# Two score rings of a four-layer graph kernel: alternating PSUM bank sets in layer 3, two products over 128 rows in layer 4

## The edit

In the third layer, `scores_l2` writes tile t to `SC` or `TP` by the parity of t, `top`, `exp_l2` and `mask` read there, and `turn_l2` puts the transposes of a tile over that tile's own scores. The waits follow: `scores_l2(t)` waits for the mask of tile t-2 in place of the exponentials of t-1, and `turn_l2` loses its wait for the mask. In the fourth layer, the zero columns of the weights are filled with second copies of W1 W2 and W3, so rows 64 to 127 of query and key repeat rows 0 to 63. POOL puts the query's high part in rows 0 to 63 of one tile `AQ` and its low part in rows 64 to 127, and two products per chunk, with the high and with the low key, take the place of three. The sum now also holds low x low. POOL gets two waits for its own work.

```diff
-            AQH = sb("aq_hi", [P, 2, P], F32R, scope)
-            AQL = sb("aq_lo", [P, 2, P], F32R, scope)
+            AQ = sb("aq_hi_lo", [P, 2, P], F32R, scope)
+            sb("aq_hold", [P, 2, P], F32, scope)
...
             def q_a(s0):
-                return stage_q(s0, 1, TQH, TQL, lambda b: AQH[:, b:b + 1, :], lambda b: AQL[:, b:b + 1, :])
+                def step(t, b):
+                    wait(pool, scored, s0 + t - 1)
+                    pool.tensor_copy(AQ[0:64, b:b + 1, :], TQH[0:64, 0:1, cols(t)])
+                    pool.tensor_copy(AQ[64:P, b:b + 1, :], TQL[64:P, 0:1, cols(t)]).then_inc(q_staged, 1)
+                return step
...
                 pipeline(pool, (0, q_a(SCO[name])))
+                pool.wait_ge(q_staged, SCO[name] + NT)
                 if name == "A0":
...
+                    pool.wait_ge(x_beta, 1)
...
-                    act.activation(expt[b][:, 0:N], SC[:, 0:N], ACT.Exp, bias=nmax[:, bass.ds(t, 1)],
+                    act.activation(expt[b][:, 0:N], [SC, TP][b][:, 0:N], ACT.Exp, bias=nmax[:, bass.ds(t, 1)],
...
-            def scores_l2(s0):
+            def scores_l2(s0, m0):
                 def step(t, b):
                     wait(pe, q_staged, s0 + t + 1)
-                    wait(pe, exped, s0 + t)
+                    wait(pe, masked, m0 + t - 1)
...
-                                ins = pe.matmul(SC[:, c:c + n], q[:, b, k, :], k2[:, KB + k, c:c + n],
+                                ins = pe.matmul([SC, TP][b][:, c:c + n], q[:, b, k, :], k2[:, KB + k, c:c + n],
...
-            def turn_l2(s0, m0):
+            def turn_l2(s0):
                 def step(t, b):
                     wait(pe, exped, s0 + t + 1)
-                    wait(pe, masked, m0 + t)
                     for j in range(NT):
-                        ins = pe.transpose(TP[:, j * P:(j + 1) * P], expt[b][:, j * P:(j + 1) * P], ident[:, :])
+                        ins = pe.transpose([SC, TP][b][:, j * P:(j + 1) * P], expt[b][:, j * P:(j + 1) * P], ident[:, :])
...
                     for c, n in CHUNKS:
-                        for m, (q, k2) in enumerate([(AQH, TQH), (AQL, TQH), (AQH, TQL)]):
-                            ins = pe.matmul([SC, TP][b][:, c:c + n], q[:, b, :], k2[:, 1, c:c + n], start=(m == 0),
-                                            stop=(m == 2))
+                        pe.matmul([SC, TP][b][:, c:c + n], AQ[:, b, :], TQH[:, 1, c:c + n], start=True, stop=False)
+                        ins = pe.matmul([SC, TP][b][:, c:c + n], AQ[:, b, :], TQL[:, 1, c:c + n], start=False,
+                                        stop=True)
...
-                    dve.tensor_reduce(one(nmax, t), SC[:, 0:N], AX.X, ALU.max, negate=True).then_inc(maxed, 1)
+                    dve.tensor_reduce(one(nmax, t), [SC, TP][b][:, 0:N], AX.X, ALU.max, negate=True).then_inc(maxed, 1)
...
-                    dve.tensor_tensor(strip, TPS, AT[:, :, cols(t)], ALU.mult).then_inc(masked, 1)
+                    dve.tensor_tensor(strip, turned_a[b], AT[:, :, cols(t)], ALU.mult).then_inc(masked, 1)
...
-            dve.memset(raw[:, :, 64:128], 0.0)
-            dve.memset(raw[:, :, 192:256], 0.0).then_inc(raw_ready, 1)
+            dve.tensor_copy(raw[:, :, 64:128], W12[:, :, :])
+            dve.tensor_copy(raw[:, :, 192:256], raw[:, :, 128:192]).then_inc(raw_ready, 1)
```

More of the change, by code:

```diff
@@ L894, in _ @@
                 pe.wait_ge(proj_hi, PJ[name] + NT)
-                pipeline(pe, (0, scores_l2(SCO[name])), (1, turn_l2(SCO[name], MSK[name])), (2, gather(name, one)))
+                pipeline(pe, (0, scores_l2(SCO[name], MSK[name])), (1, turn_l2(SCO[name])), (2, gather(name, one)))
             def gather_s(t):
```

## The computation

```
proj = x @ W;  Wh, Ws = split(proj)
scores = Wh @ Ws.T                      # 1354 x 1354, inner size 256
a = softmax(scores) * adj
x = leaky_relu(a @ Wh + x)
```

```
Q = X @ W1;  K = X @ W3
logits = Q @ W2 @ K.T                   # inner size 64
A = softmax(logits kept where the sorted mass before them is below 0.9)
X = A @ X
```

## Baseline

| | |
|---|---|
| median of 3 runs | 1182.63 us (1181.18 to 1183.73) |
| the profiled execution: device time | 1182.82 us |
| its span, first to last instruction | 1181.0 us |
| mean granted TensorE clock | 0.913 of full |
| busy: PE, DVE, ACT, POOL | 948.8, 756.2, 512.4, 37.6 us |
| first score stage of layer 3 (L2a) | 283 to 395 us |
| second (L2b) | 433 to 544 us |
| nucleus score stages A0 and A1 | 571 to 605 us, 823 to 857 us |

### Its profile

One profiled execution on the slowest core, in us unless ns is written; L12 is line 12 of the kernel. 1 busy time (PEld: TensorE's weight loads), 2 busy tenths in 40 slices (PEclk: granted clock), 3 DMA queues, 4 the chain that ended last, 5 costly groups with the idle time before them and its releaser, 6 DMA issues.

```text
span 1181.0 us, 14131 instructions
## 1 busy us (share of the span) xinstructions
PE 948.8 (80%) x4873; PEld 782.4 (66%) x4873; DVE 756.2 (64%) x1288; ACT 512.4 (43%) x886; POOL 37.6 (3%) x101
## 2 busy tenths in 40 slices
PE   4998899957999779996789498979798047966883
PEld 3788788856899778996668347867543024555773
DVE  4653455453566436774479993323599999996994
ACT  4104744264233332334568814423588851022332
POOL 0000000000010000000130000000100000000000
PEclk9999999978999899997999798989989569996997
DMA  9000000000000000001114200001112001000001
GB/s 344 19 1 1 21 1 1 1 1 1 1 0 0 19 1 1 1 0 47 50 49 138 84 0 1 1 18 45 41 49 73 1 0 50 0 1 1 1 0 48
DMA packets 42896, 32.69 MB, mean 28 GB/s; under 512 B 3218, under 2 KB 40796, under 8 KB 42844
## 3 DMA queue, kind: packets, MB, share of 16 engines
q1 hardware_dynamic: 42844, 32.02, 8.7%
HBM read 30.63 MB, written 1.39 MB: 27 GB/s over the span
## 4 chain that ended last, share of the span: by engine, by line
DVE 17%; PE 17%; issue 13%; ACT 6%; ACTq 0%; DVEq 0%; POOL 0%
PE out L791 6%; ACT u_rows_a L590 4%; DVE run L1386 3%; PE scores L822 2%; DVE e_strip L1502 2%; PE scores L907 2%; DVE tmp L1377 2%; DVE small L1285 2%; DVE is_tie L1455 1%; DVE e_strip L1506 1%; DVE kept_tile L1377 1%; PE turned_ps L925 1%; PE scores L832 1%; PE turned_ps L832 1%; PE scores L701 1%
## 5 line engine op out<-in xcount | busy, mean ns | idle before, releaser
L590 ACT ACTIVATE u_rows_a<-e_rows,small 128x1354 f32<-128x1354 f32 x104 | 146.6, 1411 | 20.1 <-DVE small L1324 20.1
L762 PE MATMUL out<-feat,adj_t 128*128 128x256 f32 (+1 forms) x484 | 109.2, 384 | 1.5 <-DVE x_rows L1100 1.5
L791 PE MATMUL out<-h_rows,adj_strip 128*128 128x256 f32 x484 | 109.5, 383 | 0.0
L762 PEld LDWEIGHTS out<-feat,adj_t 128*128 128x128 f32 x484 | 92.6, 192 | 16.1 <-DVE x_rows L1100 1.9
L791 PEld LDWEIGHTS out<-h_rows,adj_strip 128*128 128x128 f32 x484 | 91.9, 193 | 11.9
L907 PE MATMUL scores<-feat_fb,adj_strip 128*128 128x512 f32 x154 | 73.5, 636 | 18.6 <-ACT feat_fb L615 15.1
L484 ACT ACTIVATE y_rows<-scores,small 128x1354 f32<-128x1354 f32 x22 | 30.7, 1393 | 128.9 <-DVE small L1237 128.9
L1330 DVE SCALAR_TENSOR_TENSOR tmp<-e_rows,small 128x1354 f32<-128x1354 f32 x52 | 84.5, 1625 | 0.0
L691 PE MATMUL turned_ps<-ident,tmp 128*128 128x128 f32 x132 | 30.6, 329 | 55.4 <-ACT tmp L425 38.3
L907 PEld LDWEIGHTS scores<-feat_fb,adj_strip 128*128 128x128 f32 x154 | 31.5, 207 | 57.9 <-issue 38.6
L1237 DVE TENSOR_REDUCE small<-scores 128x1354 f32 (+1 forms) x22 | 34.5, 1569 | 45.7 <-PE scores L802 45.7
(11 more groups left out here) (330 smaller groups left out, 2214.0 us busy)
## 6 DMA issues: line engine op xcount, KB each, us to landing
adj_strip<-in_adjT SPq DMA_DIRECT2D x22, 704.0 KB, 4.7
adj_t<-in_adjT SPq DMA_DIRECT2D x11, 704.0 KB, 13.0
u_weights<-in_L_gnn_U SPq DMA_DIRECT2D x8, 256.0 KB, 5.2
x_rows<-in_x SPq DMA_DIRECT2D x2, 512.0 KB, 4.1
tmp<-in_L_gnn_W_stack SPq DMA_DIRECT2D x2, 512.0 KB, 4.4
out_rows<-y_rows SPq DMA_DIRECT2D x2, 512.0 KB
tmp<-in_L_gnn_U SPq DMA_DIRECT2D x2, 256.0 KB, 2.9
x_rows<-in_x SPq DMA_DIRECT2D x1, 384.0 KB, 6.5
```

The source lines that it names most:

```text
L590: act.activation(out2[:, (k % 2) * N:(k % 2 + 1) * N], E[:, t, :], [ACT.Relu, ACT.Sign][k % 2], bias=nudged[:, t:t + 1], accum_out=[relu_s ...
L762: ins = pe.matmul(bank[:, 0:n], AT[:, j, cols(t)], features[:, j, 0:n], start=(j == 0), stop=(j == NT - 1))
L791: ins = pe.matmul(OUT[b][:, 0:D], ADJ[:, b, j, :], H[:, j, :], start=(j == 0), stop=(j == NT - 1))
```

## Timing with the edit

The edit saved 1.3% of the run time.

The changed kernel took 1166.53 us (median of 4 runs, 1165.79 to 1168.38) beside 1183.06 for the kernel before (1181.18 to 1183.73): ratio 0.9865, 95% interval 0.9848 to 0.9882, so 16.5 us less. The time lies in the predicted range and 1.7 us above the predicted 1164.8.

What follows compares the result with a forecast made beforehand. PE bounds the steady third layer; loops of waits bound its fills and the nucleus stages. Gains 6.2 + 5.2 - 1.7 + 8.4 - 0.12 = 18.0 us off 1182.82 gave 1164.8 us, range 1161 to 1172.

Steps and rivals of the forecast that it cites:

- The fills: Start of both third-layer score stages: tile 2's scores start earlier, gaining 6.2 us in the first and 5.2 in the second.
- The clock in the fills: Third-layer fills: TensorE's clock falls in one of the two, costing 1.7 us (bounds 0 and 3.4 for both).
- The steady tiles: Third layer after the fill: tiles stay at 8.8 us, the new mask wait covered with 1.76 us to spare.
- The nucleus: Nucleus scores: three of nine matmuls per tile go, 0.62 us less per loop, 4.2 us per stage, 8.4 for both.
- the rival with the falling clock: Nucleus loop: the clock falls; low half the time 1173.2 us, low throughout 1180; chance 0.15.
- the row with full speed after a 2.06 us pause: First third-layer fill before the change: clock stayed full after tile 2's 2.06 us pause, cited against a nucleus clock fall.
- The rule named there: Skill rule cited for the nucleus clock fall: waits between bursts of matmuls let them run cold; no size given.
- Small terms: Fourth-layer weight copies replacing memsets cost 0.12 us; POOL's half-row copies and added waits cost 0.
- the branch for ties: First nucleus stage's search: low x low changes last digits and triggers tie work, 52 to 85 us, total 1233; chance 0.03.

Runs made afterwards that it cites:

- The wait put back alone: Changed kernel whose third-layer scores again also wait for the exponentials of the tile before: 1178.25 us, ratio 0.9960 to the kernel before.
- the third-layer part: Kernel before with only the third-layer changes of the diff: 1174.20 us, ratio 0.9923 to the kernel before.
- the products in the loop: Changed kernel plus three unread 512-column products after each nucleus tile's scores are signalled: 1168.52 us, ratio 0.9878 to the kernel before.
- the third product: Changed kernel with a third product per chunk again in the nucleus scores, into an unread bank, ahead of the signal: 1173.06 us, ratio 0.9907.
- The second series: Changed kernel run again, unaltered: 1169.09 us, ratio 0.9873 to the kernel before.

## Afterwards

### Why the prediction came out as it did

**The fills, 6.2 and 5.2 us: right, step by step.** 6.33 and 5.26 in the profile, and tile 1 behind tile 0, the transposes behind the exponentials, tile 2 behind the mask. In the second fill the mask stood behind tile 1's maximum in DVE's list, as drawn (436.30 + 1.48 = 437.78; it started at 437.79). The wait put back alone cost the whole of it.

**The clock in the fills, 1.7 us: the size was right, and the count depends on the execution.** In five profiled executions of alternating sets without idle products ahead (the changed kernel twice, the third-layer part, the products in the loop, the third product) the second of them had a fall in both fills, the last in one, the other three in none: 3 in 10 fills, each of 1.6 us. I took one of two.

**The steady tiles: right.** 8.81 us per tile, clock 1.00, and the mask ends 1.75 us ahead of the scores that wait for it (455.50, 457.25), where 1.76 were expected.

**The nucleus, 8.4 us: the step that failed.** The prediction said "Five run at full clock, 5 x 0.62 = 3.1". Loops at full clock are indeed 4.98 us for 5.58 (I had 4.9 for 5.51, a mean that took in a shorter first loop), and with the clock held the stage gives 3.0 us as worked out. But the step assumed that the clock stays as the rows of before show it for nine matmuls. With six it fell in each of the ten nucleus stages profiled without products in the loop, and a slow loop takes up to 6.12 us, longer than the old one. Per stage 24.5 us of five loops became 25.4 to 26.7, 1.5 us more on the mean (0.9 to 2.2): about half of the gain. That is the rival with the falling clock at about half its strength. It had 15%, because the loop's pauses, put at 1.2 us, are short and the row with full speed after a 2.06 us pause spoke against it. That row is followed by full work; in the loop the pauses come again with every tile. The rule named there, the Trainium skill's (TensorE: Matmul & The Clock Gate, Loop structure matters more than you think), was the better guide. The bad case on that page is a long wait for DMA between matmuls; the trace agrees for the short waits of this loop too, with a granted clock of 0.66 and 0.56 in windows with a slow loop, and 1.00 when the waits are filled.

**Small terms: right.** A weight copy is 0.22 us for 0.17. A copy of 64 rows on POOL takes 0.29 us, as one of 128 did, so that term is 0. The Trainium skill (GPSIMD Engine Reference, 2.1 Instruction dispatch) states that every core gets the same instruction, from which the prediction worked out a term of 0; the trace agrees. The tie marks (L1461) are still 11, so the branch for ties was not taken in the first nucleus stage.

**Why the total is near all the same.** Less from the nucleus (4.4 us) was met by no fall in the fills (1.7) and by 1.6 us less in untouched stretches. Both are luck: the prediction had no reason for either. In those stretches the granted clock moved the same way as the time (0.91 to 0.89 ahead of the second fill, which got longer, 0.92 to 0.93 between and 0.84 to 0.85 behind the nucleus stages, which got shorter). The second series, with both fills slow in its profile, is at 15.1 us. The mean of what the change is worth lies between, and neither series alone gives it to 1 us.

### What to carry to other kernels

When matmuls are taken out of a loop of waits, price the loop at both levels of the clock: here 0.6 us per loop were gained at the higher, and up to 0.5 lost again (6.12 for 5.58) where the lower was granted. Before such a cut, look whether PE has work from elsewhere for the pauses; products that nobody reads gave 5.5 us behind the projections and, with those behind the signals in the loops, 7.7, though the times alone do not tell these two apart. And when several executions of one program differ, read the granted clock by stretch before giving the difference a cause in the code.

### What the runs showed that I had not expected

The same instructions reached tile 0's maximum of the first fill anywhere from 289.5 to 293.9 us (without products ahead of it), with the granted clock at 0.77 or 0.89 in different stretches on the way. Runs of one kernel on one chip spread over 2 to 8 us, and in most series of eight runs or more the longest had the lowest mean clock; that is more than most terms of the sum.

A full-clock start does not protect a stage: with 1.00 up to 565 us, the clock fell between 565 and 575, behind 5 us in which PE was busy for 2.9. Where the pauses were filled, it stayed at 1.00 behind the start of every nucleus stage.
